# P x V with P as the stationary operand and 17 moving columns, whole-array masks and interleaved stack rows, in a one-core transformer layer

## The chip, the cores and the metric

The kernel runs on one core of one Trainium2 chip. The metric is the device time of one execution in microseconds (us). Three runs of the kernel before gave 547.81, 550.64 and 555.82 us, so its median is 550.64 us. The profile is that of one more closely watched execution; its times count from its first instruction.

## The reference

The layer is attention, a layernorm, a feed-forward block and a second layernorm, for an input of 16 batches of 256 tokens and 256 channels in fp32. Cut to what matters:

```python
# attention, for each of 16 batches: T = 256 tokens, 16 heads of 16 channels, latent of 64
c_kv   = x @ Wdkv.T                                        # down projection
q      = (x @ Wdq.T @ Wuq.T) per head;  q_lat = q @ k_eff  # k_eff = (Wdq.T @ Wuq.T @ Wuk)
scores = q_lat @ c_kv.T / sqrt(16), causal
P      = softmax(scores)
y      = (P @ c_kv) @ v_eff                                # v_eff = Wuv.T @ Wo.T
x      = layernorm(x + y)
# feed-forward: weights quantised in blocks of 32, 256 -> 1024 -> 256
x      = layernorm(x + gelu(x @ w_up + b_up) @ w_dn + b_dn)
```

## The kernel before

The program has two blocks, one after the other. The attention block works on the 16 batches in a software pipeline; the feed-forward block on 8 units of 512 tokens. The change touches the attention block alone.

**Steps and units.** The order of the work is written out by hand for each engine. TensorE (PE) runs `step` once per batch position s, and within it a loop over 12 units u. At one s it works on five batches: `old` (s-1), `now` (s), `nxt` (s+1), `far` (s+2) and `farther` (s+3). A unit is a block of 128 queries by 128 keys for a group of 4 of the 16 heads; three blocks (0,0), (1,0), (1,1) make the causal triangle, and (0,0) and (1,1) are diagonal, so 8 of the 12 units are. At each u, PE computes `first_scores(nxt, u)` (queries on partitions; VectorE takes row maxima from them in `maxima`) and `second_scores` of `now` or `old` (keys on partitions, with the negated maxima as extra rows; ScalarE exponentiates them in `exponentials` into `p0` and `p1`). Both go to pairs of PSUM banks, PS1 and PS2, so PE can be two units ahead of VectorE and of ScalarE.

**Scores.** q and k are each split into three bf16 parts, and the products of parts are summed by stacking 6 pairs of 16 channels on the partitions of `q_stk` and `k_stk` (96 rows). SyncE copies each part to its rows by 12 DMAs of 128 KB a batch; `first_scores` at u = 0 waits for them (`stk_loaded`). Product r has rows 16r to 16r+15. Two more rows carry a mask for the off-diagonal quarter of a diagonal block, and three more the maxima, so the first scores contract 98 rows and the second 101. The triangle in a diagonal block is laid in ahead of the scores by two matmuls of 64 stationary columns (half of the identity) and 256 moving columns (half a mask), one for each half of the block (L331 to L333, L349 to L351).

**P x V.** `values(b, g)` handles one group of 4 heads. V is stationary: each head's 16 channels, a column of ones for the softmax sum and padding make 32 columns, so four heads fill the array side by side. P is moving, 256 and then 128 queries, in fp32. The result is transposed (channels on partitions) in one bank, `PV`. ScalarE copies it to `yT` (`save_yT`, twice a batch), PE turns it back by 4 transposes for each of two token tiles (`y_transposes`, at u = 8 and u = 10 of the next step) into the banks `SIDE` and `PROJ[0]`, and VectorE divides by the sum (`invert_sum`, `normalise`). `values` stands at u = 3, 6 (for `old`) and u = 9, 11 (for `now`).

**Other PE work of a step.** `projection` for q and k of `far` (u = 0, 2), `v_product` (u = 4), `x_transposes` and `down_projection` of `farther` (u = 5, 7), `nmax_transposes` (u = 1, into `SIDE`). PE's matmuls are recorded at the line of the helper `mm`, L313, whatever calls it. One fp32 matmul is two matmul instructions, each with its own weight load.

**SyncE.** One queue, in order: x of `farther`, x again for the residual, the maxima of `now` (waits for `nmT_saved`), the 12 stack DMAs of `far` (the first waits until all second scores of `old` are issued, since it overwrites their stack), and two small ones.

Of the kernel before, what the change touches and what calls it, by code (L numbers as in the profile page):

```python
# [45 lines left out]
def mk_layer(nc, x, Wdq, Wuq, Wdkv, Wuk, Wuv, Wo, up_w, up_b, dn_w, dn_b, out):  # L46
# [14 lines left out]
    NPROD = 6  # L61
    MROW = NPROD * D
    SROW = MROW + 2
    ROWS = SROW + 3
    HALF = P // 2
# [17 lines left out]
    with ExitStack() as top:  # L83
# [3 lines left out]
        def sem(name):  # L87
# [20 lines left out]
        half_made, half_set = sem("half_made"), sem("half_set")  # L108
# [16 lines left out]
        pv_ready, yT_saved = sem("pv_ready"), sem("yT_saved")  # L125
        y_ready, rs_done, yn_done, resid_done, stats_done = (
            sem(n) for n in ("y_ready", "rs_done", "yn_done", "resid_done", "stats_done"))
# [45 lines left out]
        with ExitStack() as pa:  # L173
            ident_bf = tile(pa, "ident_bf", [P, P], BF16)
            mask_qk = tile(pa, "mask_qk", [P, G, HALF], BF16)
            mask_kq = tile(pa, "mask_kq", [P, G, HALF], BF16)

            half_q = tile(pa, "half_q", [TB, T], BF16)
            half_k = tile(pa, "half_k", [TB + 3, T], BF16)
# [37 lines left out]
            yT = [tile(pa, f"yT{i}", [P, 2, T], F32) for i in range(2)]  # L217
# [12 lines left out]
            PV, SIDE = bank[6], bank[7]  # L230
# [11 lines left out]
            with nc.Block() as block:  # L242

                @block.sync
                def _(sp):
# [17 lines left out]
                    def step(i, s):  # L263
# [7 lines left out]
                        if live(i, s):  # L271
                            b = Batch(i, s)
                            if b.after(3):
                                sp.wait_ge(resid_done, (b.n - 2) * TB)
                            sp.dma_start(xr[b.m][:], x_v[:, bass.ds(b.n * TB, TB), :]).then_inc(xr_loaded[b.m], 16)

                            sp.wait_ge(nmT_saved, b.n + 1)
                            sp.dma_start(q_stk[b.m][SROW:ROWS, :, :], nmT[:, :]).then_inc(nmax_loaded[b.m], 16)

                        if live(i, s + 2):  # L280
# [30 lines left out]
                def _(pe):  # L311
# [6 lines left out]
                    def first_scores(b, u):  # L318

                        if u == 0 and b.known == 0:  # L320

                            pe.wait_ge(rows_set, 16)
                            pe.wait_ge(half_set, 6 * 16)
# [6 lines left out]
                        if diagonal:  # L330
                            for j in range(2):  # L331
                                half = slice(j * HALF, (j + 1) * HALF)
                                mm(ps[half, :, half], ident_bf[:, half], mask_qk[:], stop=False, skip_group_check=True)  # L333
                        for j in range(G):
                            last = mm(ps[:, j, :], q_stk[b.m][0:SROW, h0 + j, qb * P:(qb + 1) * P],
                                      k_stk[b.m][0:SROW, h0 + j, kb * P:(kb + 1) * P],
# [3 lines left out]
                    def second_scores(b, u):  # L340
# [7 lines left out]
                        if diagonal:  # L348
                            for j in range(2):  # L349
                                half = slice(j * HALF, (j + 1) * HALF)  # L350
                                mm(ps[half, :, half], ident_bf[:, half], mask_kq[:], stop=False, skip_group_check=True)  # L351
# [50 lines left out]
                    def nmax_transposes(b):  # L402
                        pe.wait_ge(nm_split, (b.n + 1) * NM_STEPS)
                        if b.after(2):
                            pe.wait_ge(yn_done, (b.n - 2) * TB + 1)
                        elif b.after(1):
                            pe.wait_ge(nmT_saved, b.n)
                        for t in range(TB):
                            last = nc.tensor.transpose(SIDE[:, :].bitcast(BF16)[:, t * P:(t + 1) * P],
# [3 lines left out]
                    def values(b, g):  # L413
# [4 lines left out]
                        if g % 2 == 0 and (b.after(1) or g == 2):  # L418
                            pe.wait_ge(yT_saved, b.n * 2 + g // 2)
                        cols = (g % 2) * T  # L420
                        for j in range(G):
                            h = G * g + j
                            mm(PV[BLK * j:BLK * (j + 1), cols:cols + T], v_sb[b.m][:, 0, h, :], p0[:, h, :],
                               stop=False, skip_group_check=True)
                        for j in range(G):
                            h = G * g + j
                            last = mm(PV[BLK * j:BLK * (j + 1), cols + P:cols + T], v_sb[b.m][:, 1, h, :], p1[:, h, :],
                                      start=False, skip_group_check=True)
                        last.then_inc(pv_ready, 1)

                    def y_transposes(b, t):

                        ps = SIDE if t == 0 else PROJ[0]
                        if t == 0:
                            pe.wait_ge(yT_saved, (b.n + 1) * 2)
                            if b.known is None or b.known + 1 < NB:
                                pe.wait_ge(nmT_saved, b.n + 2)
                            else:
                                pe.wait_ge(yn_done, b.n * TB - 1)
                        elif b.known is None or b.known + 4 < NB:  # L440
                            pe.wait_ge(xT_saved, b.n + 5)
                        elif b.known + 3 < NB:
                            pe.wait_ge(k_rest, b.n + 4)
                        else:
                            pe.wait_ge(yn_done, b.n * TB)
# [854 lines left out]
```

## Time and profile before

| | |
|---|---|
| median of 3 runs | 550.64 us (547.81 to 555.82) |
| span of the profiled execution | 555.2 us |
| attention block | from the start to about 402 us |
| from the first batch's `nmax_transposes` to the last one's | 57.3 to 383.3 us, 15 batch periods |
| feed-forward block | from about 402 us to the end |
| PE matmul busy | 478.3 us, 86% |
| VectorE, ScalarE, GpSimd busy | 65%, 55%, 29% |
| mean granted TensorE clock | 0.868 of 2.4 GHz |

No time other than its span is given for the profiled execution; 555.2 us lies near the slowest of the three runs (555.82 us). Everything below is worked out against the span and then moved to the median. A matmul's record lasts longer than the array is held by it, since matmuls are pipelined; the distance from one start to the next is what it costs in a row of matmuls.

### The profile page before, as it was taken

Reading aid. Unit: us, or ns where it says so; the run is one execution under the profiler, and the core shown is the slowest. Engines: PE = TensorE matmul, PEld = TensorE weight load, DVE = VectorE, ACT = ScalarE, POOL = GpSimd, SP = SyncE. Lnnn points to the kernel's source line nnn. Section 1 sums busy time; section 2 is a strip of 40 time slices with the busy share of each in tenths; the row PEclk is TensorE's granted clock in tenths of the full one; section 3 lists DMA queues with packets and bytes.
Section 4 is the critical chain, followed back from the end, with each engine's and each line's share of the span. In section 5 each row is a group of like instructions: output and inputs, shape, how many; then the busy total and the mean of one; then the engine's idle time right before and its main releaser. Section 6 shows DMA issues by size and latency. Waiting matters only on the chain. (4 is left out here: it accounts for less than half of the span.)

```text
span 555.2 us, 12703 instructions
## 1 busy us (share of the span) xinstructions
PE 478.3 (86%) x4405; PEld 344.0 (62%) x4405; DVE 362.7 (65%) x888; ACT 305.1 (55%) x535; POOL 161.6 (29%) x304
## 2 busy tenths in 40 slices
PE   3435998998999899899899899798769999999990
PEld 2323765665666566556566566455459988888880
DVE  2225676687577578668567668646576587777786
ACT  1302465666566466567457457434557776667660
POOL 4101223224223122232132233202230146644452
PEclk9757599799699699799699789856969999999996
DMA  7489749479489497597596695700000010111112
GB/s 217 91 105 146 99 97 141 69 99 151 65 113 121 81 129 95 85 145 86 78 121 107 97 107 89 92 13 3 2 0 2 1 38 2 40 38 38 38 39 77
DMA packets 47069, 43.77 MB, mean 79 GB/s; under 512 B 5213, under 2 KB 46773, under 8 KB 47029
## 3 DMA queue, kind: packets, MB, share of 16 engines
q1 hardware_dynamic: 46672, 43.08, 51.2%
q8 instruction: 23, 0.38, 0.4%
q10 hardware_dynamic: 357, 0.17, 0.2%
q14 instruction: 17, 0.14, 0.1%
HBM read 11.21 MB, written 4.19 MB: 28 GB/s over the span
## 5 line engine op out<-in xcount | busy, mean ns | idle before, releaser
L773 DVE TENSOR_REDUCE nmax<-bank 128x4 f32<-128x512 f32 x192 | 132.0, 688 | 117.3 <-PE bank L313 116.4
L553 ACT ACTIVATE p<-bank 128x512 f32<-128x512 f32 x192 | 114.2, 597 | 119.1 <-PE bank L313 118.6
L313 PE MATMUL bank<-k_stk,q_stk 98*128 98x128 bf16 x768 | 85.8, 243 | 0.2 <-DVE nmax L773 0.2
L313 PE MATMUL bank<-q_stk,k_stk 101*128 101x128 bf16 x768 | 84.5, 240 | 0.4 <-ACT p L553 0.4
L313 PE MATMUL bank<-mask_qk,ident_bf 128*64 128x256 bf16 x256 | 42.0, 325 | 37.2 <-DMA k_stk<-k_part 36.6
L313 PEld LDWEIGHTS bank<-k_stk,q_stk 98*128 98x128 bf16 x768 | 49.4, 106 | 30.0 <-issue 14.8
L1068 PE MATMUL bank<-w_q,h_hi 128*128 128x256 f32 x256 | 66.0, 292 | 1.1 <-DVE h_lo L1206 0.9
L1206 DVE TENSOR_TENSOR h_lo<-h_f,h_hi 128x512 fp32r<-128x512 f32 x64 | 52.9, 835 | 20.2 <-ACT h_hi L1103 20.0
L1095 ACT ACTIVATE h_f<-bank,up_bias 128x512 f32<-128x512 f32 x64 | 44.1, 689 | 38.6 <-PE bank L1058 37.3
L313 PEld LDWEIGHTS bank<-q_stk,k_stk 101*128 101x128 bf16 x768 | 52.1, 106 | 19.1 <-issue 6.7
L1068 PE MATMUL bank<-w_q,h_lo 128*128 128x256 f32 x256 | 63.8, 280 | 0.0
L313 PE MATMUL bank<-p,v_sb 128*32 128x256 f32 (+1 forms) x1024 | 61.5, 364 | 0.0
L713 POOL TENSOR_TENSOR q_part<-q_r,q_part 128x512 bf16<-128x512 f32 x16 | 18.5, 1159 | 143.3 <-ACT q_part L601 143.3
L313 PEld LDWEIGHTS bank<-mask_qk,ident_bf 128*64 128x64 bf16 x256 | 14.7, 111 | 63.1 <-issue 40.5
L1058 PE MATMUL bank<-x1T_hi,w_q 128*128 128x512 f32 x128 | 51.7, 404 | 1.5 <-DVE x1T_lo L1201 1.5
L1068 PEld LDWEIGHTS bank<-w_q,h_hi 128*128 128x128 f32 x256 | 48.1, 188 | 7.0 <-DVE h_lo L1206 3.6
L1058 PE MATMUL bank<-x1T_lo,w_q 128*128 128x512 f32 x128 | 51.6, 403 | 0.0
L1068 PEld LDWEIGHTS bank<-w_q,h_lo 128*128 128x128 f32 x256 | 48.2, 188 | 1.8
L313 PE MATMUL bank<-mask_kq,ident_bf 128*64 128x256 bf16 x256 | 42.1, 326 | 0.8 <-ACT p L553 0.7
L313 PEld LDWEIGHTS bank<-p,v_sb 128*32 128x32 f32 x1024 | 28.6, 117 | 21.8 <-issue 7.2
L1103 ACT ACTIVATE h_hi<-h_f 128x512 fp32r<-128x512 f32 x64 | 40.5, 633 | 2.0
L719 POOL TENSOR_TENSOR resid<-yn,xr 128x256 f32 (+1 forms) x32 | 23.2, 727 | 55.8 <-DVE yn L826 55.8
(145 smaller groups left out, 714.1 us busy)
## 6 DMA issues: line engine op xcount, KB each, us to landing
q_stk<-q_part SPq DMA_DIRECT2D x96, 128.0 KB, 4.7
k_stk<-k_part SPq DMA_DIRECT2D x96, 128.0 KB, 5.6
x_in<-in_L_attn_x_dram SPq DMA_DIRECT2D x16, 256.0 KB, 5.1
xr<-in_L_attn_x_dram SPq DMA_DIRECT2D x16, 256.0 KB, 5.1
out_dram<-y SPq DMA_DIRECT2D x8, 512.0 KB, 2.9
cc<-cc_low SPq DMA_DIRECT2D x32, 64.0 KB, 5.5
w_raw<-in_L_ffn_up_kernel_dram SPq DMA_DIRECT2D x1, 1024.0 KB, 8.5
w_raw<-n_L_ffn_down_kernel_dram SPq DMA_DIRECT2D x1, 1024.0 KB, 8.8
```

The source lines that it names most:

```text
L313: return nc.tensor.matmul(o, lhsT, rhs, start=start, stop=stop, **kw)
L553: nc.scalar.activation(dst, PS2[u % 2][:, :].rearrange("p (h q) -> p h q", h=G), ACT.Exp, scale=SCALE).then_inc(exp_done, 1)
L713: pool.tensor_tensor(part[:, :, :], rest[:, :, :], mid[:, :, :], ALU.subtract).then_inc(done, 1)
L719: pool.tensor_tensor(resid[:, bass.ds(b.n * TB + t, 1), :], yn[:, t:t + 1, :], xr[b.m][:, t:t + 1, :], ALU.add).then_inc(resid_done, 1)
L773: nc.vector.tensor_reduce(nmax[:, u % 3, h0:h0 + G], PS1[u % 2][:, :].rearrange("p (h k) -> p h k", h=G), axis=AX_X, op=ALU.max, negate=Tr ...
L1058: last = nc.tensor.matmul(UP[f % 2][:, :], wq_up[:, c, f * P:(f + 1) * P], part[b.m][:, c, :], start=k == 0, stop=k == 3)
L1068: last = nc.tensor.matmul(DN[t][:, 0:C], part[f % 4][:, t * P:(t + 1) * P], wq_dn[:, f, :], start=f == 0 and part is h_hi, stop=f == FC - ...
L1095: nc.scalar.activation(h_f[f % 4][:], UP[f % 2][:, :], ACT.Gelu_apprx_tanh, bias=up_bias[:, f:f + 1]).then_inc(h_done, 1)
L1103: nc.scalar.activation(h_hi[f % 4][:], h_f[f % 4][:], ACT.Copy).then_inc(h_hi_done, 1)
L1206: nc.vector.tensor_tensor(h_lo[f % 4][:], h_f[f % 4][:], h_hi[f % 4][:].bitcast(F32), ALU.subtract).then_inc(h_lo_done, 1)
```

## The change

- `values` is turned round. P is stationary (128 keys by 128 queries, fp32), and a head's 16 columns of V and the column of ones are moving: 17 columns. For each head there are three matmuls: keys 0 to 127 for each of the two query tiles, and keys 128 to 255 for the second. The results come out with queries on partitions, in two banks `Y[0]` and `Y[1]`, one for each token tile.
- `y_transposes`, `save_yT`, the tiles `yT` and their waits go. `invert_sum` and `normalise` of both tiles read `Y` and stand together at u = 7; before, the first stood at u = 9 and the second after the unit loop, between the steps of `split_nmax`.
- `SIDE` is gone, so `nmax_transposes` writes to `PROJ[0]`, and the k projection of `far` waits until ScalarE has copied that away (`nmT_saved`).
- The triangle mask is one matmul with 128 stationary and 512 moving columns. The two mask rows of the stacks go: 96 and 99 rows are contracted.
- Product r has rows r, r+6, r+12, ... of the stack, so the 16 channels of one DMA go to 16 partitions six apart; before, they were adjacent.
- The constants are prepared accordingly, once, at the start.

```diff
@@ SyncE
-   stk[b.m][r * D:(r + 1) * D, :, :].rearrange("d (h c) t -> d h (c t)", c=CC),
+   stk[b.m][r:MROW:NPROD, :, :].rearrange("d (h c) t -> d h (c t)", c=CC),
@@ first_scores (second_scores alike, with mask_kq)
    if diagonal:
-       for j in range(2):
-           half = slice(j * HALF, (j + 1) * HALF)
-           mm(ps[half, :, half], ident_bf[:, half], mask_qk[:], stop=False, skip_group_check=True)
+       mm(ps[:], ident_bf[:], mask_qk[:], stop=False, skip_group_check=True)
@@ projection
-   if ps is PROJ[0] and b.after(4):
-       pe.wait_ge(yn_done, (b.n - 3) * TB)
+   if ps is PROJ[0] and b.after(2):
+       pe.wait_ge(nmT_saved, b.n - 1)
@@ nmax_transposes
-   nc.tensor.transpose(SIDE[:, :].bitcast(BF16)[:, t * P:(t + 1) * P], nm_part[:, t, :, :], ident_bf[:])
+   nc.tensor.transpose(PROJ[0][:, :].bitcast(BF16)[:, t * P:(t + 1) * P], nm_part[:, t, :, :], ident_bf[:])
@@ values
-   if g % 2 == 0 and (b.after(1) or g == 2):
-       pe.wait_ge(yT_saved, b.n * 2 + g // 2)
-   cols = (g % 2) * T
-   for j in range(G):
-       h = G * g + j
-       mm(PV[BLK * j:BLK * (j + 1), cols:cols + T], v_sb[b.m][:, 0, h, :], p0[:, h, :], stop=False, ...)
-   for j in range(G):
-       h = G * g + j
-       last = mm(PV[BLK * j:BLK * (j + 1), cols + P:cols + T], v_sb[b.m][:, 1, h, :], p1[:, h, :], start=False, ...)
+   if g == 0 and b.after(1):
+       pe.wait_ge(yn_done, b.n * TB)
+   for h in range(G * g, G * (g + 1)):
+       cols = slice(h * BLK, h * BLK + D + 1)
+       mm(Y[0][:, cols], p0[:, h, 0:P], v_sb[b.m][:, 0, h, 0:D + 1], ...)
+       mm(Y[1][:, cols], p0[:, h, P:T], v_sb[b.m][:, 0, h, 0:D + 1], stop=False, ...)
+       last = mm(Y[1][:, cols], p1[:, h, :], v_sb[b.m][:, 1, h, 0:D + 1], start=False, ...)
@@ step of TensorE
-   if u == 8 and has_old:
-       y_transposes(old, 0)
-   if u == 10 and has_old:
-       y_transposes(old, 1)
@@ step of ScalarE
-   if u == 6 and has_old:
-       save_yT(old, 1)
-   (u == 11)  save_yT(now, 0)
@@ step of VectorE
-   if u == 9 and has_old:
+   if u == 7 and has_old:
        invert_sum(old, 0)
+       invert_sum(old, 1)
        normalise(old, 0)
+       normalise(old, 1)
...
-   (after the loop, between the steps of split_nmax)  invert_sum(old, 1), normalise(old, 1)
```

## Rows read from the trace of the kernel before

**Rows 1.** `nmax_transposes`, once a batch: ns min/median/max, first and last start.
```profile
L409 PE MATMUL bank<-ident_bf,nm_part x32: 217/221/314, 57.3 to 383.3; 128*128 128x128 bf16 x32
```

**Rows 2.** Busy time in stretches; after the engines, PEclk, DMA share, GB/s.
```profile
57.30:383.20 325.90, 303.03 (x3238) 198.53 (x3237) 222.01 (x557) 188.41 (x347) 82.26 (x101) 0.86 0.71 97
180.00:183.40 3.40, 1.48 (x25) 0.85 (x17) 1.94 (x10) 1.59 (x4) 0.72 (x1) 1.00 0.98 199
183.50:193.60 10.10, 10.10 (x73) 6.84 (x72) 5.34 (x13) 5.00 (x9) 1.77 (x2) 0.50 0.22 41
227.90:234.60 6.70, 6.70 (x55) 4.29 (x53) 4.27 (x10) 3.90 (x8) 0.00 (x0) 0.50 0.01 4
```

**Rows 3.** Longest waits within 57.3 to 383.2 us: total, times, longest.
```profile
PE bank L313 <- DMA k_stk<-k_part: 21.2, 13, 3.7
```

**Rows 4.** PE in order of time at full clock, parts of one step: start, us.
```profile
205.41 0.30 PE L313 MATMUL bank<-mask_qk,ident_bf 128*64 128x256 bf16 x2 [0.55 <-DMA k_stk<-k_part]
...
207.06 0.73 PE L313 MATMUL bank<-cc,wq_part 128*128 128x256 f32 x4 [0.46 <-DMA cc<-cc_low]
...
214.74 0.40 PE L313 MATMUL bank<-k_stk,q_stk 98*128 98x128 bf16 x4
215.07 0.30 PE L313 MATMUL bank<-mask_kq,ident_bf 128*64 128x256 bf16 x2
215.30 0.40 PE L313 MATMUL bank<-q_stk,k_stk 101*128 101x128 bf16 x4
215.63 0.86 PE L313 MATMUL bank<-p,v_sb 128*32 128x256 f32 x16
216.42 0.40 PE L313 MATMUL bank<-k_stk,q_stk 98*128 98x128 bf16 x4
...
218.69 0.39 PE L313 MATMUL bank<-q_stk,k_stk 101*128 101x128 bf16 x4
218.91 0.60 PE L447 MATMUL bank<-ident,yT 128*128 128x128 f32 x4
219.45 0.30 PE L313 MATMUL bank<-mask_qk,ident_bf 128*64 128x256 bf16 x2
```

**Rows 5.** PE, the end of that step and the start of the next.
```profile
223.48 0.86 PE L313 MATMUL bank<-p,v_sb 128*32 128x256 f32 x16
226.23 0.30 PE L313 MATMUL bank<-mask_qk,ident_bf 128*64 128x256 bf16 x2 [1.89 <-DMA k_stk<-k_part]
```

**Rows 6.** Weight loads of 128 fp32 columns in order of time, at full clock.
```profile
446.19 0.19 PEld L1068 LDWEIGHTS bank<-w_q,h_hi 128*128 128x128 f32 x1
446.30 0.19 PEld L1068 LDWEIGHTS bank<-w_q,h_lo 128*128 128x128 f32 x1
```

**Rows 7.** The second load's matmul and the next, 256 moving columns.
```profile
446.42 0.28 PE L1068 MATMUL bank<-w_q,h_lo 128*128 128x256 f32 x1
446.54 0.28 PE L1068 MATMUL bank<-w_q,h_hi 128*128 128x256 f32 x1
```

**Rows 8.** SyncE's queue, the stack DMAs of that step: start, time to issue.
```profile
211.17 1.90 SPq L290 DMA_DIRECT2D q_stk<-q_part  x3
...
218.33 0.61 SPq L290 DMA_DIRECT2D k_stk<-k_part  x1
```

**Rows 9.** Groups by line and shape: busy us, mean ns, idle before.
```profile
L773 DVE TENSOR_REDUCE nmax<-bank 128x4 f32<-128x512 f32 x192 | 132.0, 688 | 117.3 <-PE bank L313 116.4 <-DVE nm_part L793 0.5
...
L826 DVE TENSOR_TENSOR yn<-bank,rs 128x256 f32<-128x256 f32 x32 | 13.6, 424 | 1.5
...
L817 DVE RECIPROCAL rs<-bank 128x16 f32<-128x16 f32 x32 | 7.9, 247 | 4.8 <-PE bank L447 4.8
...
L566 ACT ACTIVATE nmT<-bank 48x256 bf16<-48x256 bf16 x16 | 5.9, 370 | 0.3
```

**Rows 10.** PE at half clock, P x V and what follows it.
```profile
361.85 1.51 PE L313 MATMUL bank<-p,v_sb 128*32 128x256 f32 x16
363.29 0.61 PE L313 MATMUL bank<-k_stk,q_stk 98*128 98x128 bf16 x4
```

More of the change, by code:

```diff
@@ L61, in mk_layer @@
     NPROD = 6
+    ROWS_SET = 13
     MROW = NPROD * D
-    SROW = MROW + 2
-    ROWS = SROW + 3
-    HALF = P // 2
+    ROWS = MROW + 3
     SCALE = float(D) ** -0.5
@@ L124, in mk_layer @@
         s2_ready, exp_done = sem("s2_ready"), sem("exp_done")
-        pv_ready, yT_saved = sem("pv_ready"), sem("yT_saved")
-        y_ready, rs_done, yn_done, resid_done, stats_done = (
-            sem(n) for n in ("y_ready", "rs_done", "yn_done", "resid_done", "stats_done"))
+        pv_ready = sem("pv_ready")
+        rs_done, yn_done, resid_done, stats_done = (
+            sem(n) for n in ("rs_done", "yn_done", "resid_done", "stats_done"))
         quant = sem("quant")
@@ L174, in mk_layer @@
             ident_bf = tile(pa, "ident_bf", [P, P], BF16)
[L175 to L179, printed above, removed]
+            mask_qk = tile(pa, "mask_qk", [P, G, P], BF16)
+            mask_kq = tile(pa, "mask_kq", [P, G, P], BF16)
+            ones_k = tile(pa, "ones_k", [3, T], BF16)
             p0 = tile(pa, "p0", [P, H, T], F32)
@@ L216, in mk_layer @@
             p1 = tile(pa, "p1", [P, H, P], F32)
-            yT = [tile(pa, f"yT{i}", [P, 2, T], F32) for i in range(2)]
             rs = tile(pa, "rs", [P, TB, H], F32)
@@ L320, in first_scores @@
                         if u == 0 and b.known == 0:
[L322 to L323 removed]
+                            pe.wait_ge(rows_set, ROWS_SET)
+                            pe.wait_ge(ones_set, 3 * 16)
                         if u == 0:
@@ L348, in second_scores @@
                         if diagonal:
-                            for j in range(2):
-                                half = slice(j * HALF, (j + 1) * HALF)
-                                mm(ps[half, :, half], ident_bf[:, half], mask_kq[:], stop=False, skip_group_check=True)
+                            mm(ps[:], ident_bf[:], mask_kq[:], stop=False, skip_group_check=True)
                         for j in range(G):
@@ L403, in nmax_transposes @@
                         pe.wait_ge(nm_split, (b.n + 1) * NM_STEPS)
-                        if b.after(2):
-                            pe.wait_ge(yn_done, (b.n - 2) * TB + 1)
-                        elif b.after(1):
+                        if b.known is None or b.known + 2 < NB:
+                            pe.wait_ge(xT_saved, b.n + 3)
+                        elif b.known + 1 < NB:
+                            pe.wait_ge(k_rest, b.n + 2)
+                        else:
                             pe.wait_ge(nmT_saved, b.n)
                         for t in range(TB):
-                            last = nc.tensor.transpose(SIDE[:, :].bitcast(BF16)[:, t * P:(t + 1) * P],
+                            last = nc.tensor.transpose(PROJ[0][:, :].bitcast(BF16)[:, t * P:(t + 1) * P],
                                                        nm_part[:, t, :, :], ident_bf[:])
@@ L425, in values @@
-                        for j in range(G):
-                            h = G * g + j
-                            last = mm(PV[BLK * j:BLK * (j + 1), cols + P:cols + T], v_sb[b.m][:, 1, h, :], p1[:, h, :],
-                                      start=False, skip_group_check=True)
-                        last.then_inc(pv_ready, 1)
[L431 to L445, printed above, removed]
-                        for g in range(G):
-                            last = nc.tensor.transpose(ps[:, g * P:(g + 1) * P],
-                                                       yT[g // 2][:, g % 2, t * P:(t + 1) * P], ident[:])
-                        last.then_inc(y_ready, 1)
@@ new lines, in values @@
+                        if g == 0 and b.after(1):
+                            pe.wait_ge(yn_done, b.n * TB)
+                        for h in range(G * g, G * (g + 1)):
+                            cols = slice(h * BLK, h * BLK + D + 1)
+                            mm(Y[0][:, cols], p0[:, h, 0:P], v_sb[b.m][:, 0, h, 0:D + 1], skip_group_check=True)
+                            mm(Y[1][:, cols], p0[:, h, P:T], v_sb[b.m][:, 0, h, 0:D + 1], stop=False, skip_group_check=True)
+                            last = mm(Y[1][:, cols], p1[:, h, :], v_sb[b.m][:, 1, h, 0:D + 1], start=False,
+                                      skip_group_check=True)
@@ L642, in step @@
                             if u == 11 and has_now:
-                                save_yT(now, 0)
                                 slice_out(now.n)
@@ L688, in _ @@
                                            pattern=[[-1, P]], channel_multiplier=1).then_inc(const_made, 1)
[L690 to L703 removed]
+                    pool.affine_select(out=mask_qk[:], in_=mask_qk[:], compare_op=ALU.is_ge, fill=-3.0e38, base=0,
+                                       pattern=[[0, G], [-1, P]], channel_multiplier=1).then_inc(rows_set, 1)
+                    pool.affine_select(out=mask_kq[:], in_=mask_kq[:], compare_op=ALU.is_ge, fill=-3.0e38, base=0,
+                                       pattern=[[0, G], [1, P]], channel_multiplier=-1).then_inc(rows_set, 1)
                     for t in range(3):
```

59 lines of the change are left out of this document (14 added, 45 removed).

## The prediction

> **What bounds the kernel now.** I read the times of `nmax_transposes` first, since they mark one point of every step: 15 batch periods from 57.3 to 383.3 us, 21.73 us each [rows 1]. Every microsecond that a step gains or loses counts 16 times; the feed-forward block is untouched and starts when attention ends. The busy times of that stretch come next: VectorE 222 of 326 us (14.8 a batch), ScalarE 188 (12.6), PE 303 [rows 2]. Then PE in order of time: at full clock its instructions follow each other without a gap that a releaser explains, from the step's first mask at 205.41 us to its last P x V, which starts at 223.48 and takes 0.79, apart from 0.46 us for a small DMA [rows 4, 5]. That is 18.4 us of PE work a batch. What fills the rest of 21.73 us is two things. PE waits at the head of a step for the stack DMAs, 21.2 us in 13 steps, 1.4 a batch [rows 3], 1.89 us in the next step shown [rows 5]. And the granted clock falls from 2.4 to 1.2 GHz after such a wait: in 180.0 to 183.4 us PE was busy for 1.48 us only, and from 183.5 to 193.6 us it ran at 0.50, although it was busy for all 10.10 us; another such stretch is 6.7 us long [rows 2]. The mean of the stretch is 0.86 [rows 2], so 28% of the time, 6.1 us a batch, is at half clock. P x V takes 1.44 us there, for 0.79 [rows 4, 10], so some 0.45 of that time is lost, 2.7 us. The sum, 18.4 + 1.4 + 2.7 = 22.5, is 0.8 over the measured period: good enough to argue with, and I know that it leans high. So PE's instruction stream bounds attention, with its clock as the second term.
>
> **P x V.** Removed: four groups a batch of 0.79 us (215.63 to 216.42), 3.16 us. PE also pauses before each: the group of four score matmuls ahead of it starts 0.33 us earlier (215.30 to 215.63), while such a group ahead of full-width work takes 0.22 (218.69 to 218.91), so 0.11 four times, 0.4. Removed too: eight transposes, four of them in 0.54 (218.91 to 219.45), together 1.08 [rows 4]. In all -4.6 us.
>
> Added: 16 heads x 3 matmuls x 2 instructions (an fp32 matmul is two) = 96 a batch, each with a fresh load of 128 columns of P and 17 moving columns. The moving side is small: 256 columns go in 0.12 us from start to start [rows 7], and even at two passes 17 columns take 0.016. The load is what counts. After a transpose, the two loads of `w_q` start at 446.19 and 446.30, 0.11 apart; the second's matmul starts at 446.42, 0.12 after its load has begun [rows 6, 7]. So a load holds the load path for 0.11 us, and the matmul waits for it. With 256 moving columns that hides behind the matmul before; behind 17 nothing hides. 96 x 0.109 = 10.5 us. Bounds: 0.12 a load (11.5 us) from above [rows 7]; from below the 0.056 at which bf16 score matmuls with their 128-column loads follow each other, four in 0.22 [rows 4], 5.4 us. I take 0.109, since rows 6 are of the same type and width.
>
> TensorE: Matmul & The Clock Gate (LDWEIGHTS) in the Trainium skill has a load last its columns over 1.2 GHz, 107 ns for 128; rows 6 agree, and by it the term would be 10.2 us. TensorEngine Tiling (Array Packing), Performance Considerations, in the Trainium skill says of a moving side of at most 32 columns to swap the operands and tile the columns four ways. That is the kernel before, so the rule speaks against this change; its price is what the sum here comes to, +5.9 us a batch ahead of the masks.
>
> **Masks.** Now two matmuls of 64 stationary columns run side by side in 0.23 us (215.07 to 215.30), after the same pause (214.74 to 215.07 where 0.22 would do) [rows 4]: 0.34. One matmul of 512 columns is not in the attention rows; four of 128 take 0.22 with their loads, so 0.22 [rows 4]. That is -0.12, with 16 masks a batch -1.9 us. Bounds: nothing gained; at best -2.4 (0.15 each). Contracting 96 rows for 98 changes nothing, as groups of 98 and 101 rows cost the same.
>
> **What moves.** The 12 stack DMAs are issued from 211.17 to 218.94 us, 0.65 each [rows 8], and the last lands when PE starts, at 226.2 [rows 5]: 12 x 128 KB in 15.1 us, 104 GB/s. Issue alone would end 7 us earlier, so PE waits for their transfer. SBUF — State Buffer (Door 1: The DMA port swizzle) in the Trainium skill gives a DMA on 16 adjacent partitions 4 of 16 ports and 104 GB/s; the rows agree, and by its map rows six apart reach 13 ports. Faster or not, the 1.4 us of waiting goes: all four P x V groups lie behind the point that frees the stack (u = 3), so the 15.1 us between the first issue and the landing face some 18 us instead of 13 to 14.
>
> ScalarE loses two copies a batch, VectorE its waits for the transposes; neither is the bound. VectorE does 2 x (0.247 + 0.424) = 1.34 us in a row at u = 7 [rows 9]. `maxima(nxt, 8)` is queued behind it, and `first_scores(10)` waits for that, but the 2.6 us of P x V at u = 9 stand between. That P x V waits for `yn_done` itself: three units (six score groups of 0.22, some four masks of 0.22) together 2.2 us, and the down projection lie between it and the P x V at u = 6, against one score group, one maxima of 0.69 [rows 9] and 1.34, 2.25 us. Nothing; at most 0.3 us. GpSimd's `residual` gets its input earlier and stays behind `quantise`. The k projection waits for `nmT_saved` behind three score groups and masks, 1 us or more, against 0.11 of transposes and a copy of 0.37 [rows 9]: nothing, at most 0.5. Behind both waits stand all later scores, and VectorE and ScalarE with them. The constants are made once, while PE still waits for its first stacks: nothing, at most 2 us in all.
>
> **The sum at full clock.** 18.4 - 4.6 - 1.9 + 10.5 = 22.4 us of PE work a batch, bounds 21.9 and 25.3 with masks and waits at their worst.
>
> **The clock.** A P x V group is now 24 loads of 0.109, 2.6 us, in which columns stream for 0.4 us at most. Before, the clock fell after a wait of 1.9 us that ended at 226.2 us [rows 5]; it stood at 0.50 from 227.9 us [rows 2]. PE counts as busy in the new group, but that is not what holds the clock: it was busy for all of 183.5 to 193.6 us and the clock stayed down [rows 2]. No row shows whether loads count; I take it that they do not, because that stretch at half clock is full of loads (6.84 of 10.10 us [rows 2]) and they did not lift it. So each of the four groups a batch is a chance to fall. Between groups lie two to four units with whole-array masks, which fill the array better than before and bring it back. I take one fall a batch of 7 to 10 us [rows 2]; it costs half of that, as loads and long masks double outright: 3.5 to 5.0 us. Period 25.9 to 27.4. The sum for the kernel before was 0.8 too high; taking half of that off, and the middle, gives 26.3: (26.3 - 21.73) x 16 = +73 us, and by my estimate 7 more for the last batches, whose P x V has no score work around it to lift the clock. The profile's execution goes from 555.2 to 635, the median from 550.6 to 631.
>
> **The rivals.**
> A, the forecast: loads bound P x V, and the clock falls about once a batch. One short fall in two batches gives 22.4 + 1.7 = 24.1, +38, 589; two falls a batch of 8 us give 30.4, +139, 690. Chance 0.62.
> B: loads count for the clock, or the groups are too short, and it holds; with no waits for stacks it then holds throughout. For it: no idle time is left. Against it: the 10.10 us above. 22.4 - 21.73 is +0.7 a batch (+0.2 to +2), +11 us: 562 (554 to 583). Chance 0.18. TensorE: Matmul & The Clock Gate (Why this matters for your kernels) in the Trainium skill asks for TensorE to be kept busy without idle gaps, and loads back to back leave none; by that rule B comes out, 562. The trace agrees only that the clock falls after waits [rows 2, 5].
> C, the other side: a load of P overlaps the load or matmul ahead of it, as bf16 ones do, and costs 0.056. 22.4 - 5.1 = 17.3 us of work, no DMA wait, groups of 1.3 us that leave the clock mostly up (1 to 2 us a batch): 19, -2.7 x 16 = -44, 507 (480 to 530). It decides from a load of 0.10 if the clock holds, (21.73 - 11.9) / 96, and of 0.06 with one fall a batch. Against it: rows 6 and 7. Chance 0.12.
> D: the clock stays down for most of the time, since a group at half clock lasts 5.2 us. Period over 31, 700 and more. Against it: the denser masks. Chance 0.08.
>
> **How the numbers follow.** The likeliest is 631. The range takes in A and B, 557 to 690, and leaves out C, D and B's low end. A measurement of this kernel can tell some 2%, 11 us, from no change. Faster by more is C, 0.12; within 2% is half of B, 0.09; slower is the rest, 0.79.
>
> **What would show it.** Loads of p, 96 a batch, 0.11 us apart at full clock and twice that at half; P x V groups of 2.6 us, with VectorE and ScalarE idle in the second half of each; masks 0.22 us ahead of their scores; no wait for `k_stk` at the head of a step; a period near 26 us and a granted clock near 0.8 in attention. I am wrong on the fast side if loads come closer than 0.10 us; a clock over 0.95 in attention means B; a period bound by VectorE or ScalarE would mean that the 2.6 us groups starve them, which I cost at nothing.

## The result and the profile after

The changed kernel's median is 682.28 us (661.65 to 694.54, 6 runs), that of the kernel before in the same job 550.66 us (547.81 to 555.82, 6 runs). The ratio is 1.206, with a 95% interval of 1.195 to 1.217: slower by a fifth. Four of its six executions, the profiled one (the slowest, 694.54 us, clock 0.762) among them, showed a lower granted clock than the other two (661.65 us at 0.804 and 670.04 us at 0.793), and the ratio is formed without the four; the medians alone would give 1.24.

The profiled execution has a span of 692.4 us against 555.2, so 137.2 more. The first and last start of `nmax_transposes` cut that into three. The view is that of one line's instructions; it answers to [rows 1].

```profile
L404 PE MATMUL bank<-ident_bf,nm_part x32: 311/314/314, 47.0 to 497.3; 128*128 128x128 bf16 x32
```

From the first to the last it is 450.2 us where it was 325.9: 15 periods of 30.0 us in place of 21.7, +124.3. The first comes at 47.0 us and not at 57.3: -10.3. From the last to the end of the kernel it is 195.2 us for 172.0: +23.2. The three add up to 137.2.

Next the busy times in stretches, as [rows 2]: the attention block's steady part, then five stretches that follow each other, and the last batches.

```profile
70.50:497.20 426.70, 426.70 (x3186) 372.95 (x3184) 207.25 (x536) 162.00 (x299) 77.14 (x97) 0.72 0.25 69
...
151.30:165.00 13.70, 13.70 (x82) 11.94 (x81) 5.44 (x15) 4.20 (x8) 1.29 (x2) 0.50 0.16 44
165.00:175.20 10.20, 10.20 (x106) 9.38 (x105) 5.47 (x15) 5.31 (x10) 2.93 (x3) 1.00 0.48 129
175.20:178.60 3.40, 3.40 (x17) 2.30 (x15) 1.92 (x6) 1.13 (x2) 0.00 (x0) 0.50 0.33 89
178.60:182.00 3.40, 3.40 (x38) 3.16 (x36) 1.96 (x4) 1.25 (x3) 1.41 (x2) 1.00 0.08 19
182.00:195.70 13.70, 13.70 (x82) 11.94 (x82) 5.42 (x14) 4.18 (x8) 1.30 (x2) 0.50 0.15 45
...
479.00:530.00 51.00, 49.97 (x271) 44.07 (x271) 15.97 (x55) 12.79 (x24) 6.02 (x9) 0.50 0.01 1
```

PE is busy for all of 426.70 us, VectorE and ScalarE for about half or less: PE's stream is the bound, without a hole in it. The granted clock is 0.72 where it was 0.86. The stretches show how: 13.70 us at half clock, 10.20 at full, 3.40 at half, 3.40 at full, and 30.7 us after the first line the same again (182.00 against 151.30; 81 to 82 matmuls in 13.70 us both times). So in this execution the clock falls twice a batch, and 17.1 of 30.7 us are at half. At full clock the same work would take 17.1 / 2 + 13.6 = 22.15 us. After 479 us, with the last scores and P x V, it stays down.

The work itself, PE in order of time. First at full clock, then at half; these answer to [rows 4, 5] and [rows 10].

```profile
196.28 0.39 PE L310 MATMUL bank<-mask_qk,ident_bf 128*128 128x512 bf16 x1
196.51 0.39 PE L310 MATMUL bank<-k_stk,q_stk 96*128 96x128 bf16 x4
196.74 0.38 PE L310 MATMUL bank<-mask_kq,ident_bf 128*128 128x512 bf16 x1
196.96 0.39 PE L310 MATMUL bank<-q_stk,k_stk 99*128 99x128 bf16 x4
197.18 2.80 PE L310 MATMUL bank<-v_sb,p 128*128 128x17 f32 x24
199.83 0.38 PE L310 MATMUL bank<-k_stk,q_stk 96*128 96x128 bf16 x4
...
203.03 2.80 PE L310 MATMUL bank<-v_sb,p 128*128 128x17 f32 x24
205.68 0.41 PE L310 MATMUL bank<-k_stk,q_stk 96*128 96x128 bf16 x4
205.90 0.62 PE L310 MATMUL bank<-mask_kq,ident_bf 128*128 128x512 bf16 x1
```

```profile
185.30 5.24 PE L310 MATMUL bank<-v_sb,p 128*128 128x17 f32 x24
190.38 0.59 PE L310 MATMUL bank<-mask_qk,ident_bf 128*128 128x512 bf16 x1
190.76 0.63 PE L310 MATMUL bank<-k_stk,q_stk 96*128 96x128 bf16 x4
191.19 0.63 PE L310 MATMUL bank<-mask_kq,ident_bf 128*128 128x512 bf16 x1
```

A group of 24 loads takes 2.65 us (197.18 to 199.83), 0.110 us a load, and 5.08 us at half clock (185.30 to 190.38), 0.212 a load. A whole-array mask takes 0.23 us to the scores behind it (196.28 to 196.51), 0.22 the next time (196.74 to 196.96). The mask at 205.90 us already takes 0.41 to the next start: there the clock has fallen, right behind the group that began at 203.03. The other fall, at 182.0 us, comes inside a group. It shows in the two stretches around it, which hold nothing but the group's loads, with 17 columns behind each, and a few scores:

```profile
180.30:182.00 1.70, 1.70 (x18) 1.70 (x17) 0.50 (x1) 0.26 (x1) 1.06 (x2) 1.00 0.17 39
182.00:183.00 1.00, 1.00 (x9) 1.00 (x9) 0.00 (x0) 0.00 (x0) 0.00 (x0) 0.51 0.49 129
```

PE had no gap in either. So what lowered the clock here was not idle time.

Who waits, in the steady part, answers to [rows 3] (engine, line, what it waited for: us in total, times, longest).

```profile
ACT p L519 <- PE bank L310: 234.7, 141, 5.7
DVE nmax L718 <- PE bank L310: 216.0, 124, 5.6
...
PE bank L310 <- DVE nmax L718: 0.4, 1, 0.4
PE bank L310 <- DMA q_stk<-nmT: 0.4, 1, 0.4
```

No wait of PE for `k_stk` is left: the last two lines are all that PE waited for from 47.0 to 497.3 us. The two engines behind it now stand still for over half of the time, both for PE.

### The profile page after: what moved, and what is told of

Its sections match the earlier page's. It is cut to its first block and busy times, and to the rows that moved or that the text cites. A ratio compares the mean times of both kernels' runs of the same rounds, so it can differ in the third digit from the quotient of the medians.

```text
span 692.4 us, 12847 instructions
## 1 busy us (share of the span) xinstructions
PE 650.0 (94%) x4533; PEld 564.8 (82%) x4533; DVE 358.4 (52%) x888; ACT 287.3 (41%) x503; POOL 158.9 (23%) x299
## 5 line engine op out<-in xcount | busy, mean ns | idle before, releaser
L310 PE MATMUL bank<-v_sb,p 128*128 128x17 f32 x1536 | 235.4, 302 | 0.0
L310 PEld LDWEIGHTS bank<-v_sb,p 128*128 128x128 f32 x1536 | 233.3, 242 | 0.0
L310 PEld LDWEIGHTS bank<-k_stk,q_stk 96*128 96x128 bf16 x768 | 76.1, 127 | 31.6 <-issue 20.5
L310 PEld LDWEIGHTS bank<-q_stk,k_stk 99*128 99x128 bf16 x768 | 77.2, 125 | 26.4 <-issue 19.2
L310 PE MATMUL bank<-q_stk,k_stk 99*128 99x128 bf16 x768 | 97.9, 267 | 0.0
L310 PE MATMUL bank<-k_stk,q_stk 96*128 96x128 bf16 x768 | 96.5, 263 | 0.8 <-DVE nmax L718 0.7
L310 PE MATMUL bank<-mask_qk,ident_bf 128*128 128x512 bf16 x128 | 64.0, 500 | 6.6 <-DMA k_stk<-k_part 6.0
L310 PE MATMUL bank<-mask_kq,ident_bf 128*128 128x512 bf16 x128 | 65.6, 512 | 1.4 <-ACT p L519 1.0
L674 POOL TENSOR_TENSOR qt_y<-qt_y,qt_m 128x256 f32<-128x256 f32 x16 | 11.6, 726 | 119.4 <-DVE qt_y L817 119.4
L310 PE MATMUL bank<-xT,wdT 128*128 128x256 f32 x64 | 30.6, 629 | 0.7 <-ACT xT L539 0.7
```

The source lines that it names most:

```text
L310: return nc.tensor.matmul(o, lhsT, rhs, start=start, stop=stop, **kw)
L674: ins = pool.tensor_tensor(qt_y[:], qt_y[:], qt_m[:], ALU.subtract)
```

## The experiments

Twelve kernels, in three jobs, each with the kernel before beside it (medians 553.0, 555.4 and 550.6 us). "Period" is the mean distance between two `nmax_transposes`, over 15.

**1. More moving columns, the same loads.** In P x V, 56 columns of `v_sb` move in place of 17. Those beyond the head's own fall on the neighbours' columns in PSUM, which the next heads write over, so the edit adds useless products and nothing else.

```diff
-   mm(Y[0][:, cols], p0[:, h, 0:P], v_sb[b.m][:, 0, h, 0:D + 1], ...)
+   n = min(56, (H - h) * BLK); cols = slice(h * BLK, h * BLK + n)
+   mm(Y[0][:, cols], p0[:, h, 0:P], v0[:, cols], ...)      # v0: v_sb, heads side by side
```

> The changed kernel with 56 moving columns instead of 17 in each matmul of P x V (the columns of the next head go along and are overwritten by its own matmuls; the last head of a group of 16 moves 32). A load of P holds the load path for about 0.11 us and 56 columns in two passes stream for 0.05, so the group should still take some 2.6 us at full clock. Theory 1 (the clock falls because the array streams few columns in these groups, and the load price is as forecast): the clock in attention rises above 0.9, the period goes from 30.7 to 22.5 to 24 us, the time from about 665 to 555 to 590 us. Theory 2 (the clock falls for another reason, or loads count as work): unchanged, 655 to 695 us. Theory 3 (the moving columns add to the load time): 96 x 0.03 us a batch more, 700 us or more.

Measured: 560.15 us (559.51 to 561.33, 4 runs), ratio to before 1.029 (1.020 to 1.039). Over three times as many columns, and 122 us less than the changed kernel's median.

```profile
L405 PE MATMUL bank<-ident_bf,nm_part x32: 217/221/314, 44.4 to 377.6; 128*128 128x128 bf16 x32
...
44.40:377.60 333.20, 329.50 (x3297) 298.26 (x3353) 222.49 (x559) 169.04 (x318) 81.07 (x101) 0.99 0.35 95
...
203.45 2.84 PE L311 MATMUL bank<-v_sb,p 128*128 128x56 f32 x24
206.13 0.39 PE L311 MATMUL bank<-k_stk,q_stk 96*128 96x128 bf16 x4
```

Period 22.2 us at a clock of 0.99. That is the changed kernel's work at full clock, 22.15 us above, now as a measured period. A group of 24 loads takes 2.7 us (203.45 to 206.13), 0.112 a load, as in the changed kernel at full clock: the columns stream beside the loads, and the clock alone has changed.

**2. In between: 32 columns.** The same edit with 32 columns, a head's whole block with its padding. Nothing falls on a neighbour's columns here.

```diff
-   cols = slice(h * BLK, h * BLK + D + 1)
+   n = min(32, (H - h) * BLK); cols = slice(h * BLK, h * BLK + n)      # the rest as in 1
```

> The changed kernel with 32 moving columns in P x V in place of 17: the head's whole block of v_sb, its padding included; the loads, their order and all waits stay. 17 columns gave 682 us and 56 columns 560. Theory 1 (what streams between the loads holds the clock, and the loads hold the path in both cases, so that columns cost nothing as long as they hide in a load): a time between the two, the mean granted clock in attention between 0.72 and 0.96, and loads still 0.11 us apart at full clock. I expect 590 to 660 us. Rival (the clock of the 56-column kernel has to do with its writing over neighbouring columns or with another side of that edit, not with the count): 32 columns stay at 660 to 690 us.

Measured: 620.6 us (614.1 to 623.3, 6 runs), ratio 1.123 (1.116 to 1.129).

```profile
46.60:415.80 369.20, 367.88 (x3356) 327.98 (x3354) 219.04 (x559) 170.43 (x318) 80.83 (x101) 0.89 0.31 86
...
157.20:166.80 9.60, 9.60 (x54) 8.76 (x53) 3.04 (x11) 3.21 (x7) 1.30 (x2) 0.50 0.14 46
166.80:184.00 17.20, 17.20 (x173) 15.35 (x172) 10.98 (x28) 8.67 (x17) 4.35 (x5) 1.00 0.39 103
184.00:194.00 10.00, 10.00 (x58) 9.01 (x56) 3.46 (x10) 2.87 (x6) 1.29 (x2) 0.50 0.17 53
```

Clock 0.89, period 24.6 us. Single periods go from 18 to 28 us. Where they are 27 to 28 us long, there is one fall a batch, of about 10 us, in place of two. 17, 32 and 56 columns give 0.72, 0.89 and 0.99, with the same loads, and the times of the three kernels don't overlap (661.65 and more, 614 to 623, 559.5 to 561). That is theory 1.

**3. Interleaved rows alone.** The kernel before with `stk[b.m][r:MROW:NPROD, ...]` in the stack DMAs and nothing else.

```diff
-   stk[b.m][r * D:(r + 1) * D, :, :].rearrange(...)
+   stk[b.m][r:MROW:NPROD, :, :].rearrange(...)
```

> The kernel before with the interleaved stack rows alone. Theory 1 (sixteen adjacent partitions limit the stack DMAs, and the clock falls after the waits that this makes): the wait of 1.4 us a batch at the head of a step goes, and most of the falls of the clock with it; 18.4 us a batch plus little, so 495 to 515 us for 550.7. Rival (the transfers are limited by their 16 queues or their sources): 545 to 555 us, the same waits.

Measured: 493.89 us (492.55 to 496.49, 4 runs), ratio 0.907 (0.895 to 0.919). First `nmax_transposes` and period, then the stretch, then the page's lines on the queue and on the stack DMAs:

```profile
L409 PE MATMUL bank<-ident_bf,nm_part x32: 217/221/314, 49.8 to 321.5; 128*128 128x128 bf16 x32
...
49.80:321.50 271.70, 269.64 (x3240) 180.11 (x3238) 221.30 (x558) 184.36 (x348) 82.43 (x101) 0.98 0.42 116
...
q1 hardware_dynamic: 46672, 43.08, 30.8%
...
k_stk<-k_part SPq DMA_DIRECT2D x96, 128.0 KB, 2.4
```

The same two lines of the page of the kernel before:

```profile
q1 hardware_dynamic: 46672, 43.08, 51.2%
...
k_stk<-k_part SPq DMA_DIRECT2D x96, 128.0 KB, 5.6
```

A stack DMA lands 2.4 us after its issue where it took 5.6, and the queue takes 30.8% of the DMA engines' time (of a span of 493 us) where it took 51.2% (of 555), for the same bytes. PE waits for `k_stk` only twice, at the start. The clock goes from 0.86 to 0.98 and the period from 21.7 to 18.1 us: both the wait and what followed from it are gone. What is left is close to the 18.4 us of PE work of the prediction's first part.

**4. Whole-array masks alone.** The kernel before with one mask matmul of 128 by 512 and without the two mask rows.

```diff
-   for j in range(2): half = ...; mm(ps[half, :, half], ident_bf[:, half], mask_qk[:], ...)
+   mm(ps[:], ident_bf[:], mask_qk[:], ...)
```

> The kernel before with the whole-array masks alone. Theory 1: PE's work falls by 1.9 us a batch, but the stack DMAs still end the step 15 us after their first issue, so the wait at its head grows by about as much, and the clock falls after it as before: 540 to 560 us. Rival (the masks' pauses are on the path): 1.9 x 16 = 30 us less, 520 us.

Measured: 547.51 us (543.91 to 549.78, 10 runs), ratio 1.005 (0.999 to 1.012): no difference that the runs show.

```profile
PE bank L311 <- DMA k_stk<-k_part: 46.3, 14, 5.3
```

PE waits 46.3 us for `k_stk` in the 15 periods, where it waited 21.2 [rows 3]. That is 1.7 us a batch more, about what the masks save (1.4 us a batch, see 5): PE comes earlier to DMAs that take as long as before.

**5. Both together, without the turned P x V.** The changed kernel with the old `values`, `y_transposes` and `save_yT`.

> The changed kernel with the old P x V put back: V stationary, P moving with 256 and 128 columns, and y turned back by transposes; whole-array masks and interleaved stack rows stay. Theory 1 (the turned P x V is the loss, and the masks cost PE what the start-to-start distances say; they brought nothing alone only because PE then waited longer for the stack DMAs): interleaved rows alone gave 494 us with hardly a wait for DMA left, at a period of 18.1 us, so here the masks come off PE's time: 16 masks of some 0.1 us, 1.2 to 1.9 us a batch, period 16.5 to 17 us, 464 to 475 us. Rival: VectorE (14.8 us a batch busy) and the queue of ScalarE set the pace by then, or the masks are worth nothing: 485 to 500 us, and the waits of PE for maxima and exponentials grow by what the masks save.

Measured: 468.23 us (465.86 to 470.17, 4 runs), ratio 0.845 (0.839 to 0.850), the fastest in fp32.

```profile
L403 PE MATMUL bank<-ident_bf,nm_part x32: 217/221/314, 45.0 to 295.6; 128*128 128x128 bf16 x32
...
45.00:295.60 250.60, 245.26 (x3003) 180.07 (x3002) 217.07 (x558) 181.91 (x348) 82.47 (x101) 0.98 0.46 126
```

Period 16.7 us for 18.1 with interleaved rows alone: the masks are worth 1.4 us a batch once no DMA takes it back. VectorE is busy for 217 of 250.6 us, so little more is to be had from PE.

**6. The turned P x V alone**, and **7. with one of the other two parts.** The kernel before with the new `values`; the same with interleaved rows; the changed kernel with adjacent rows (that is, turned P x V with whole-array masks).

```diff
# the changed kernel with adjacent rows
-   stk[b.m][r:MROW:NPROD, :, :].rearrange(...)
+   stk[b.m][r * D:(r + 1) * D, :, :].rearrange(...)
```

> The kernel before with P x V turned round alone, with half-array masks and adjacent stack rows. Theory 1 (the score units between the P x V groups must bring the clock back, and half-array masks fill the array less): the clock stays at half for most of attention, 0.6 to 0.7, period 34 us or more, 720 to 850 us. Rival (masks cost only their own time): 1.9 us x 16, at the same mean clock 35 us more than the changed kernel, 700 us.

> The changed kernel with the masks in two halves of 64 stationary and 256 moving columns again and the two mask rows back in the stacks; P x V stays turned and rows interleaved. Turned P x V alone took 850 us, with whole-array masks 702, with both 682. Theory 1 (the whole-array masks are what brings the clock back between the groups, since 512 columns through the whole array stream in each; the stack's rows matter only at the start): the clock stays at half for most of the time as in the kernel with P x V turned alone, period 38 to 41 us, 810 to 850 us. Rival (either of the two other parts is enough to lift it, by taking a wait or work off PE): 680 to 740 us.

> The changed kernel with the 16 channels of a stack DMA on adjacent partitions again: one of its three parts undone. Theory 1 (with a period of 30 us and all P x V behind the point that frees the stack, the 15 us of stack DMAs are hidden, as my prediction had it, and the interleaving adds nothing to this kernel): no change beyond what this kernel scatters, 650 to 700 us, no wait for k_stk at the head of a step. Rival 1: the waits come back and the clock falls a third time, as the same P x V with adjacent rows and half-array masks took 850 us: 750 to 850 us. If it is over 750, then it was the interleaving and not the masks that separates 850 from 682.

Measured: alone 850.11 us (847.56 to 855.84, 4 runs), ratio 1.563 (1.541 to 1.586); with rows 846.69 (843.94 to 847.01, 4 runs), ratio 1.536 (1.526 to 1.547); with masks 701.96 (684.52 to 705.58, 4 runs), 1.26 times the kernel before by the medians. One row of each, in this order:

```profile
59.70:650.50 590.80, 590.50 (x3592) 487.90 (x3590) 222.90 (x568) 178.63 (x318) 81.45 (x102) 0.55 0.35 53
```

```profile
50.10:646.90 596.80, 596.80 (x3592) 492.16 (x3590) 222.23 (x568) 178.78 (x318) 81.48 (x102) 0.54 0.19 53
```

```profile
57.10:502.60 445.50, 444.09 (x3355) 389.28 (x3354) 220.17 (x568) 173.35 (x318) 81.57 (x102) 0.73 0.50 71
```

The clock is 0.55, 0.54 and 0.73; the changed kernel has 0.72. So 850 and 682 are set apart by the masks, not by the rows. In its own time on PE a mask saves 0.1 us at full clock, 16 times a batch; beside the turned P x V the masks are worth 9 to 10 us a batch (39.4 or 39.8 against 29.7 or 30.0). Nearly all of that is the clock: 39.4 us at a mean of 0.55 and 29.7 us at 0.73 are both 21.7 us at full clock. (The masks come with two stack rows less, 96 and 99 for 98 and 101, which the runs don't separate from them.) Interleaving, worth 3.6 us a batch to the kernel before, is worth nothing here in the steady part: the profiled executions of the two kernels with whole-array masks have twelve (interleaved) and eleven (adjacent) periods of 30.7 us in a row. It only brings the first `nmax_transposes` from 57.1 to 47.0 us. The measured 701.96 lies 2 us over the 650 to 700 that I expected.

**8. Shorter and longer stretches of loads.** The changed kernel with each group cut in two, one unit apart, and with two groups put together.

```diff
# cut in two: 12 loads in a piece
-   if u == 3 and has_old: values(old, 2)
+   if u == 3 and has_old: values(old, 2, first two heads)
+   if u == 4 and has_old: values(old, 2, last two heads)     # the other groups alike
# put together: 48 loads in a piece
-   if u == 3 and has_old: values(old, 2)
-   if u == 6 and has_old: values(old, 3)
+   if u == 6 and has_old: values(old, 2); values(old, 3)     # groups 0 and 1 alike, at u = 11
```

> The changed kernel with each P x V group of 4 heads cut in two: two heads (12 loads) where the group stood, the other two one unit later, so eight stretches of loads of 1.3 us a batch in place of four of 2.6 us. Instructions and their number are the same. Theory 1 (the clock falls because of a stretch of loads in one piece with hardly a column in it; cutting it up keeps full-width work between the pieces): the clock falls at most once a batch, granted mean in attention 0.8 to 1.0, period 22.5 to 27 us, 565 to 640 us. Rival (what matters is how much of the whole period is loads with 17 columns behind them, however it is spread): two falls a batch as in the changed kernel, period near 30 us, 655 to 700 us.

> The opposite of the halved groups: the changed kernel with P x V in two stretches of 48 loads a batch, 5.2 us each at full clock (groups 2 and 3 of the old batch at u = 6, groups 0 and 1 of the current one at u = 11). Instructions and their number are the same. Theory 1 (the length of a stretch decides): the clock falls at or after every stretch, and a stretch takes up to 10 us, so the mean clock is at 0.72 or below it, 680 to 760 us. Rival (the share over the period decides, or fewer and longer stretches leave a longer unbroken run of scores, in which the clock is up): 600 to 680 us, faster than the changed kernel's 682.

Measured: cut 661.67 us (636.61 to 673.03, 4 runs), 1.20 times the kernel before by the medians; joined 675.65 (671.60 to 677.69, 4 runs), ratio 1.225 (1.215 to 1.235).

```profile
43.60:465.30 421.70, 412.65 (x3296) 370.65 (x3353) 221.91 (x568) 175.89 (x319) 81.36 (x102) 0.76 0.27 75
```

```profile
46.90:475.80 428.90, 415.71 (x3310) 369.53 (x3353) 227.31 (x568) 171.32 (x318) 81.44 (x102) 0.77 0.27 74
```

Clock 0.76 and 0.77, periods of 28.1 and 28.6 us. For the changed kernel they are 0.72 and 30.0 us, but its own runs go from 661.65 to 694.54 us, so one profile of each doesn't rank the three. By the times the joined kernel is like the changed one: its median is 7 us lower, its ratio 1.225 to that one's 1.206, with intervals that touch. It should have been slower by theory 1 (680 to 760) and lies in the rival's 600 to 680. The cut kernel's median is 21 us lower and lies in the rival's 655 to 700, over my 565 to 640; one of its four runs, 636.61 us, is inside mine, and they scatter by 36 us, so some gain from cutting stays possible. What decides is thus not the length of a stretch, at least not at the size that I gave it. Changing what streams (1, 2, 7) moved the time by 62 to 164 us; cutting and joining the same loads moved it by 21 us at most.

**9. P and V in bf16.** The changed kernel, and the 468 us kernel, with P and V rounded to bf16 in P x V: one instruction for a matmul in place of two, and bf16 loads.

```diff
-   p0[:, h, 0:P] ... v_sb (F32)
+   pb[:, h, 0:P] ... v_sb (BF16)          # p1 too; exponentials write bf16
```

> The changed kernel with P (as the exponentials write it) and V rounded to bf16 in P x V: 48 matmul instructions a batch with 17 moving columns in place of 96, each with a load of 128 bf16 columns. Theory 1 (the loss is the price of fp32 loads, 0.11 us each at full clock and 96 a batch, and the clock that falls in them): bf16 loads of 128 columns follow each other every 0.056 us, so a P x V group takes 0.67 us where it took 2.6, a batch costs PE 22.4 - 10.5 + 2.7 = 14.6 us, the clock has short groups only, and VectorE with 14.8 us of work bounds: period 16.5 to 18, 460 to 500 us. Rival (it is the count of loads or the short moving side as such, 0.11 us each whatever the type): groups of 1.3 us, period 18 to 21 with some half clock, 500 to 560 us.

> The kernel of 468 us (P x V with V stationary, whole-array masks, interleaved rows) with P and V rounded to bf16 in P x V, as in the turned kernel that took 448 us in bf16. Theory 1 (in bf16 the two forms cost PE about the same, 0.67 us a group turned against some 0.35 us, a pause of 0.11 and the transposes with 0.27, and VectorE with 14.8 us a batch bounds both): period 15.2 to 16 us, 445 to 460 us, within 2% of 448. Rival (turning P x V pays once its loads cost half, since it also frees VectorE and PE of the transposes and their waits): 460 to 468 us, hardly under the fp32 version.

Measured: turned 447.96 us (445.0 to 451.7, 4 runs), ratio 0.811 (0.805 to 0.816); V stationary 453.0 (451.7 to 456.0, 4 runs), ratio 0.825 (0.818 to 0.832). Three rows of a group of the turned kernel in order of time, then its stretch:

```profile
150.78 0.20 PE L311 MATMUL bank<-v_sb,pb 128*128 128x17 bf16 x2
150.84 0.17 PE L311 MATMUL bank<-v_sb,p 128*128 128x17 bf16 x1
151.06 0.17 PE L311 MATMUL bank<-v_sb,p 128*128 128x17 bf16 x1
...
44.90:272.20 227.30, 208.78 (x2659) 163.36 (x2658) 212.67 (x558) 166.88 (x319) 81.31 (x101) 0.98 0.50 139
```

The stretch with V stationary:

```profile
45.60:277.80 232.20, 215.16 (x2495) 161.34 (x2537) 213.90 (x558) 180.21 (x348) 81.94 (x101) 0.99 0.49 136
```

The group's 12 matmuls start at 150.78 to 151.06 us, each with its load: 0.026 us apart, a quarter of the 0.110 of fp32. I had expected 0.056 and so 460 to 500 us; the direction was right, the size of the load wrong. The period is 15.1 us, VectorE is busy for 212.67 of 227.3. With V stationary it is 15.5. In bf16 the two forms differ by 1 to 2% (they ran in different jobs, so by their ratios to the kernel before), too little to call a gain; in fp32 turning costs 43% by the ratios (1.206 against 0.845).

## Why the prediction was right, and where it was not

I had 631 us, 557 to 690, slower with 0.79. The median is 682 and lies near the upper end: rival A as the forecast, by the case in it of two falls a batch of 8 us. That the change makes the kernel slower, and by P x V's loads together with the clock, is shown; the size was not hit. That the time came out inside the range was in part luck: three of the six executions lie above 690 us, and with 17.1 of 30.7 us at half clock the kernel stands between A and rival D, the clock down for most of the time, which had 0.08. By steps:

- **Bound and the old work (18.4 us).** Right: without DMA waits the kernel before has a period of 18.1 us at a clock of 0.98 (3). That its waits bring the clock down is shown too: with them went the half clock.
- **P x V, +10.5 - 4.6.** Right. 96 loads at 0.110 us, where I had 0.109 [rows 6], and the sum at full clock is 22.15 us from the changed kernel's own rows and 22.2 us as measured (1), for my 22.4. Rival C, a load of 0.056, is out for fp32. TensorE: Matmul & The Clock Gate (Weight-path perf modes) in the Trainium skill has its quick weight load for 128 columns of a type other than fp32, with about twice the speed measured; the trace agrees on the types and has a factor of four here (0.026 against 0.110).
- **Masks, -1.9.** The duration is right (0.22 to 0.23 us). Put in alone they brought nothing (4), with interleaved rows 1.4 us a batch (5), for my 1.9. Their main worth in this kernel is the clock: 148 us with adjacent rows (850.11 to 701.96, 7) and 164 with interleaved ones. I had named it only in passing, as a better filling of the array, with no number; that it is the filling, and not the two rows less, is not shown.
- **The DMA wait goes, interleaved or not.** Right: no wait for `k_stk` in the steady part of either, and the same period of 30.7 us (7). Missed: the start. The first stacks come 10.3 us earlier by the interleaving, and I had no term for it.
- **No starving, and the waits for `yn_done` and `nmT_saved` at nothing.** Right: PE has no gap. VectorE and ScalarE do stand still behind the groups, but PE never waits for them.
- **The clock: this step failed.** I took one fall a batch of 7 to 10 us, 3.5 to 5 us lost, with the argument that two to four units with whole-array masks between the groups bring the clock back. Measured are two falls, 13.7 and 3.4 us, 8.55 us lost. The rows show one thing that my argument lacked: the fall at 182.0 us is followed by the next group at 185.30, which then takes 5.1 us itself, and the clock is back only at 195.7, 5.3 us after it; the fall at 205.9 us has no group behind it for 4.6 us and is over after 3.4. So the clock does come back between the groups, but later where another group comes first. Over 15 periods the mean is 30.0 us for my 26.3: 3.7 x 15 = +56 us.
- **The last batches.** I had a sixteenth period's 4.6 us and 7 for the end, 11.6 together; measured are 23.2, with the clock at 0.50 from 479 to 530 us: another 11.6.

56 + 11.6 - 10.3 is 57 us, and the profiled span of 692.4 us is 57 more than the 635 I had for it. The miss is the clock, in the batches and at their end, less what the start gave back. The median is 12 us under that execution, and 51 over my 631.

Rival B, the clock holds, had 562 us: the kernel with 56 columns took 560. Its price was right, its condition was not met with 17 columns. Beside it I gave a rule: TensorE: Matmul & The Clock Gate (Why this matters for your kernels) in the Trainium skill keeps the clock up by avoiding idle gaps. The trace disagrees for this kind of work: PE was busy for 426.70 of 426.70 us at a mean clock of 0.72. The rule against the change, TensorEngine Tiling (Array Packing), Performance Considerations, in the Trainium skill, with its four column tiles for a side of 32, held in fp32: 468 against 682 us. In bf16 the runs do not bear it out, 453 against 448.

What stays open: why the group at 197.18 us runs through at full clock, and the clock falls in the one before 182.0 and right behind the one at 203.03. That the next group prolongs a fall is read from the order of the rows; no run here moved one group alone. How often the clock falls in the changed kernel's other runs was not traced either.

## What to carry to other kernels

Count weight loads, not multiplications: an fp32 matmul with 128 stationary columns costs two loads of 0.11 us, with 17 moving columns as with 56. A moving side of 256 columns hides such a load [rows 6, 7], and in bf16 it took 0.026. Before turning a narrow operand into the moving one, ask what the granted clock will do, since a PE that is never idle can still run at half speed, and price the work at both clocks. And test the parts of a change alone: here two of three were worth 15% together (468 us), hidden under the third, and the masks' worth alone was taken back by a DMA wait that the rows remove.

## What the runs showed of the hardware

- With the same 1536 loads and PE idle for next to nothing, the mean granted clock was 0.72, 0.89 and 0.99 with 17, 32 and 56 moving columns behind each load, and the kernel took 682, 621 and 560 us.
- One mask matmul of 512 columns through the whole array in place of two of 256 through half of it each, with two stack rows less, lifted the clock beside the turned P x V from 0.54 to 0.72: 847 to 682 us. Without the turned P x V the same edit was worth 1.4 us a batch.
- A load of 128 columns with 17 moving behind it: fp32 0.110 us at full clock and 0.212 at half; bf16 0.026 at full. TensorE: Matmul & The Clock Gate (Wait — 56ns, not 53.3ns?) in the Trainium skill states a floor of about 25 ns from start to start for small matmuls, and the bf16 rows agree.
- A 128 KB DMA to 16 partitions six apart landed in 2.4 us and one to 16 adjacent ones in 5.6, with 30.8% against 51.2% of the engines' time over the kernel. The edit alone made the kernel 9% faster.
